# Decoder layer: where GpSimd makes the feed-forward residual among its small norm operations

### Which function is being tuned?

```python
def _L1_xattn_ref(tgt, memory, ...):        # 64 x 128 tokens of 128 channels, 64 x 77 of context
    ...
    sa = jnp.einsum('bnm,bmc->bnc', attn, v) @ sa_out_w.T + sa_out_b
    x = _ln(tgt + sa, ln1_g, ln1_b)
    ...
    a = jax.nn.softmax(jnp.einsum('bhnd,bhmd->bhnm', qh, kh) / jnp.sqrt(jnp.float32(d)), axis=-1)
    ca = jnp.einsum('bhnm,bhmd->bhnd', a, vh).transpose(0, 2, 1, 3).reshape(Bx, N, Cx)
    x = _ln(x + ca @ mha_out_w.T + mha_out_b, ln2_g, ln2_b)
    ff = jax.nn.relu(x @ lin1_w.T + lin1_b) @ lin2_w.T + lin2_b
    return _ln(x + ff, ln3_g, ln3_b)
x = x + jnp.tanh(g_xattn[1]) * _L1_xattn_ref(_layernorm(x, axis=-1), ctx_1024, ...)
```

### What does the change do?

In GpSimd's list `residual2(k - 3)` and `norm(1, k - 1)` change places. Both stay between the same two pairs of gathers.

```diff
                         if on(k):
                             fetch(0, k, 1)
+                        if on(k - 1):
+                            norm(1, k - 1)
                         if on(k - 3):
                             residual2(k - 3)
-                        if on(k - 1):
-                            norm(1, k - 1)
                         if on(k):
                             fetch(1, k, 1)
```

### What did one profiled run look like?

One profiled execution on the slowest core, in us unless ns is written; L12 is line 12 of the kernel. 1 busy time (PEld: TensorE's weight loads), 2 busy tenths in 40 slices (PEclk: granted clock), 3 DMA queues, 4 the chain that ended last, 5 costly groups with the idle time before them and its releaser, 6 DMA issues. The chain is left out here.

```text
span 1182.7 us, 23071 instructions
## 1 busy us (share of the span) xinstructions
PE 995.8 (84%) x6273; PEld 746.8 (63%) x6273; DVE 936.7 (79%) x3077; ACT 788.6 (67%) x1702; POOL 596.0 (50%) x686
## 2 busy tenths in 40 slices
PE   5886788888689999924899999999999829999997
PEld 3665667676467888722567666766666527677765
DVE  4996798888667888767898998899888348888885
ACT  3664778666367777713676777777777438888876
POOL 2221587878624444365678888888874321111110
PEclk9998799999789999966899999999999859999999
DMA  3446423222568888621112211122110000000000
GB/s 103 133 125 144 138 81 91 83 89 82 191 191 261 278 281 282 218 60 32 36 35 37 38 37 35 35 39 40 33 29 4 1 1 10 26 20 18 18 27 28
DMA packets 129706, 100.79 MB, mean 85 GB/s; under 512 B 64600, under 2 KB 107392, under 8 KB 129616
## 3 DMA queue, kind: packets, MB, share of 16 engines
q1 hardware_dynamic: 115664, 57.31, 17.7%
q0 software_dynamic: 13952, 42.42, 12.1%
HBM read 43.57 MB, written 30.56 MB: 63 GB/s over the span
## 5 line engine op out<-in xcount | busy, mean ns | idle before, releaser
L2334 POOL DMA_INDIRECT c_yr<-routed_out,homes x128 | 134.9, 1054 | 40.9 <-issue 38.5
L1417 POOL DMA_INDIRECT routed_rows<-b_xnw,b_slots x128 | 125.4, 980 | 46.9 <-issue 35.8
L321 ACT ACTIVATE c_n<-c_y,c_ln_shift,c_ln_rstd 128x128 f32<-128x128 f32 x192 | 79.1, 488 | 46.0 <-POOL c_ln_shift L314 46.0
L1444 POOL TENSOR_TENSOR b_hl<-b_hf,b_hh 128x512 fp32r<-128x512 f32 x40 | 51.6, 1290 | 87.6 <-ACT b_hh L1349 87.6
L312 POOL TENSOR_TENSOR c_ln_rstd<-c_ln_vareps,half_neg 128x4 f32<-128x4 f32 x64 | 67.4, 1053 | 48.5 <-DVE c_ln_vareps L305 48.0
L2776 PE MATMUL d_psH<-d_wkh,d_xl 128*128 128x512 f32 x192 | 89.1, 464 | 0.0
L267 POOL TENSOR_TENSOR lnD_vareps<-lnD_var,eps_tile 128x4 f32<-128x4 f32 x16 | 5.9, 369 | 160.1 <-DVE lnD_var L257 160.1
L2777 PE MATMUL d_psH<-d_wkl,d_xh 128*128 128x512 f32 x192 | 76.6, 399 | 0.0
L2778 PE MATMUL d_psH<-d_wkh,d_xh 128*128 128x512 f32 x192 | 76.5, 398 | 0.0
L2838 ACT ACTIVATE d_hz<-d_sl,d_big,d_hsc 128x512 f32<-128x512 f32 x64 | 51.9, 812 | 25.8 <-DVE d_hsc L2958 25.8
L2098 PE MATMUL c_bA<-c_l2T,c_hT 128*128 128x128 f32 x512 | 62.2, 275 | 0.0
(11 more groups left out here) (397 smaller groups left out, 3295.4 us busy)
## 6 DMA issues: line engine op xcount, KB each, us to landing
b_wc<-b_we POOLq DMA_DIRECT2D x40, 624.0 KB, 4.0
b_xnw<-routed_rows SPq DMA_DIRECT2D x40, 258.0 KB, 3.9
routed_out<-b_yw SPq DMA_DIRECT2D x40, 256.0 KB, 2.6
X<-in_x SPq DMA_DIRECT2D x16, 256.0 KB, 2.9
out_x<-X SPq DMA_DIRECT2D x16, 256.0 KB, 2.3
ctxs<-in_ctx SPq DMA_DIRECT2D x16, 154.0 KB
mski<-in_mask_BxS_if SPq DMA_DIRECT2D x16, 154.0 KB, 3.9
ctxv<-in_ctx SPq DMA_DIRECT2D x16, 154.0 KB
```

Source lines behind the costliest of these rows:

```text
L321: i = act.activation(dst(b), src(b), ACT.Identity, bias=shift_t[:, slot, b:b + 1], scale=rstd_t[:, slot, b:b + 1])
L1417: pool.indirect_dma_start(out=xs, out_offset=bass.IndirectOffsetOnAxis(ap=slots[:, c, g * GB + b:g * GB + b + 1], axis=0), in_=xnw[:, g % ...
L2334: pool.indirect_dma_start(out=yr[:, g % 2, c, b, :], out_offset=None, in_=ys, in_offset=bass.IndirectOffsetOnAxis(ap=homes[:, c, g * GB + ...
```

### How fast was the old version?

| | |
|---|---|
| time, median of 3 runs (lowest, highest) | 1186.91 us (1185.28, 1187.0) |
| the profiled execution, its own time | 1184.37 us |
| its span in the profile | 1182.7 us |
| busy over the span: PE, DVE, ACT, POOL | 84%, 79%, 67%, 50% |
| start of `sum_routed` (L2342) in two rounds that follow each other | 637.78 and 661.61 us |
| POOL's idle times in that round, added | 3.66 us, of which 0.92 and 0.19 us by DVE, the rest at issues |

### What was predicted before the run?

GpSimd was taken to set the decoder layer's round; 0.54 us less in each of 13 rounds made 7 us, somewhat less where another limit holds, giving 1180.5 us, range 1175 to 1186.

### Faster or slower?

Change in run time: -0.74%.

With norm 1 in front of residual2 the kernel takes 1177.85 us (median of 5 runs, 1176.08 to 1180.53) where the kernel before took 1187.0 us (1185.28 to 1187.1) beside it: 0.9926 of the time, with a 95% interval of 0.9911 to 0.9941, so 7.0 to 10.6 us less.

What follows compares the result with a forecast made beforehand.

Steps and rivals of the forecast that it cites:

- That GpSimd sets the round: Decoder layer: a round takes GpSimd 23.83 us, 3.66 of it idle, mostly at issues; VectorE and ScalarE wait on it.
- That residual2 holds VectorE: VectorE's negative mean for norm 1 takes 1.68 us because of residual2; the new order should make it 0.19.
- about 0.7 was forecast: Residual2 may now hold up norm 3's moments on VectorE by about 0.7 us, which VectorE's slack takes.
- The sum of 0.54 us a round: GpSimd from norm 1's start to the next gather: 1.13 + 0.2 + 1.27 + 0.15 = 2.75 us instead of 3.29.
- Thirteen rounds: Thirteen rounds have both steps and gathers: 13 x 0.54 = 7 us, somewhat less where a round has another limit.
- The way to end slower: The 1.68 us is not residual2's doing; GpSimd stands still, 0.9 us lost per round, about 1198.5 us; slower had 0.11.

### Why was the prediction right?

The main cause of the measured gain: in the decoder layer GpSimd's list of operations sets most of the round, and the swap takes some 0.65 us out of that list, from 23.86 to 23.20 us a round. Of that, 0.55 us is one gap: a gather right behind norm 1's shift starts 0.70 us after the shift, while residual2 starts 0.15 us after it and leaves 0.17 us idle in front of the gather. With residual2 moved behind the gather instead, norm 1 as early as in the change, the gap came back: the round was 23.53 us, only 0.33 under before, and the time 0.9968 of that of before, where the change has 0.9926.

- **That GpSimd sets the round** was right but for one stretch. A small product added to its list made the round 0.14 us longer wherever it stood. With VectorE's moments of norm 3 moved a few steps later, residual2 no longer held VectorE for 0.68 us, and yet the round grew by 0.36, since VectorE's sum into X then stretched one of GpSimd's operations by 0.39. But from the sum of gathered rows to norm 0, the round's first norm, the path runs through VectorE. Its rows of before, and GpSimd's at their end:

```profile
639.08 0.69 DVE L2420 TENSOR_TENSOR X<-X,c_yr 128x512 f32<-128x512 f32 x1 [1.16 <-POOL c_yr L2342]
639.69 0.79 DVE L2493 TENSOR_REDUCE c_mx<-c_psS 128x8 f32<-128x616 f32 x1
640.51 0.80 DVE L2501 TENSOR_TENSOR c_sc<-c_psS,c_mx 128x616 f32<-128x616 f32 x1
...
642.61 0.16 DVE L305 TENSOR_SCALAR c_ln_vareps<-c_ln_mv 128x4 f32<-128x4 f32 x1
642.86 1.04 POOL L312 TENSOR_TENSOR c_ln_rstd<-c_ln_vareps,half_neg 128x4 f32<-128x4 f32 x1 [0.92 <-DVE c_ln_vareps L305]
```

VectorE goes from the addition to norm 0's moments without a break, two operations of another group among them, and GpSimd idles some 0.92 us for it in each of the ten rounds. The swap leaves this stretch as it was (5.08 us from the sum's start to norm 0's, before and after). VectorE's moments in front of those two operations is a change that no run here tried.

- **That residual2 holds VectorE** was right: norm 1's negative mean fell from 1.68 to 0.35 us, and norm 3's rose from 0.19 to 0.85 (0.66 more, where about 0.7 was forecast), to end within 0.03 us of residual2's end. But not all of the 1.68 us was residual2's. The operation starts 0.37 us ahead of residual2, inside a gather. In a run of the kernel before with two waits left out, where it starts as that gather ends, it takes 1.34 us. In the changed kernel it is the gather with which it ends, so 0.35 and not the 0.19 of the forecast, and norm 1 starts 1.04 us behind the gather's start where residual2 started 0.98 us behind it. The hold's direct price was small: norm 1's wait of 0.19 us behind residual2 is gone, and the gather has a wait of 0.17 there instead.
- **The sum of 0.54 us a round** left out a term: norm 3's shift. Before, it ran into VectorE's sum into X:

```profile
659.69 0.68 DVE L2556 TENSOR_TENSOR X<-X,c_o 128x512 f32<-128x512 f32 x1
...
660.09 0.34 POOL L314 TENSOR_TENSOR c_ln_shift<-c_ln_negmean,c_ln_rstd 128x4 f32<-128x4 f32 x1
660.38 1.26 POOL L2350 TENSOR_TENSOR c_r<-c_n,c_rows 128x512 f32<-128x512 f32 x1
```

It took 0.34 us, and residual1 started 0.29 us behind it. After, VectorE starts that sum 0.39 us behind norm 3's power instead of 0.73, is through with it before the shift, and the step is 0.15. This fits the two negative means, 1.87 us together before and 1.20 after, so by this reading the 0.14 is VectorE's share in the gain. With the forecast's terms at 0.52 as measured (0.55 + 0.03 - 0.06), it makes 0.66.

- **Thirteen rounds** have the steps, but not all of them gain. It is 0.65 us in ten rounds and 0.74 in the first that has residual2 (24.59 to 23.85 us). The second gains nothing (23.08 and 23.14 us). The last one with gathers gains 0.17, as its sum waits 0.43 us for the gathered rows to land. Together that is 7.4 us from the first sum of gathered rows to the last, beside the 7 forecast: a larger term and fewer rounds offset each other, which is luck. The timed runs differ by 9.15 us (7.0 to 10.6); no row accounts for the 1.8 us above 7.4, which lie within the interval.
- **The way to end slower**, that the 1.68 us was VectorE's own and GpSimd would stand still ahead of norm 1, did not come in the steady rounds, where the trace puts no idle time there down to VectorE. It did come, smaller, in the first two rounds with residual2, where GpSimd idled 0.39 and 0.58 us for norm 1's moments; in the second that took the gain of the gap:

```profile
605.97 1.05 POOL L312 TENSOR_TENSOR c_ln_rstd<-c_ln_vareps,half_neg 128x4 f32<-128x4 f32 x1 [0.58 <-DVE c_ln_vareps L305]
```

What the gap consists of was not in the prediction, which took it from the row as it stood. The kernel before with the two waits of the later gathers left out, order kept, had 0.35 us where it had 0.70: half of the gap is the gather's two waits on semaphores. Its round was 23.50 us and its time 0.997 of that of before. A gather behind an added small product that waits for nothing also starts after 0.35 us, with both waits in place. The reading that fits both is that GpSimd goes through the waits ahead of a gather while an earlier operation still runs, and cannot behind norm 1's shift, which is itself held until the power is done; residual2 gives it 1.27 us to do so. That reading is argued; the two durations are shown.

### What carries over to other kernels?

On an engine whose list sets the pace, read the starts, not the busy times: the busy share of GpSimd was 50% before and after. Then look for the stretch in which that engine itself waits (0.92 us a round here), as another engine sets the pace there. A long operation whose result nobody awaits can hide the cost of a DMA issue with waits of its own, if it stands between that issue and a short operation that waits: 0.55 us a round here. A wait that an earlier one on the same engine already covers can be left out, which gained 0.36 us a round here; the two changes together were not run. Whenever an order changes, look for what each long operation of VectorE and GpSimd meets on the other: half of an expected gain of 0.70 us a round was lost to that in one run here, and in another the round grew by 0.36.

### What did the runs show of the hardware?

VectorE and GpSimd held each other, both ways, but not in every pair of operations. VectorE's 128x4 product with a constant took 1.34 us instead of 0.19 under GpSimd's 128x512 product, 1.68 where it started 0.37 us earlier inside a gather, and 0.35 where the gather alone was in its way. Under VectorE's 128x512 sum of two tiles in SBUF (0.69 us) GpSimd's 128x4 power took 1.43 us instead of 1.04, and its 128x4 product 0.67 instead of 0.19. Where the power came first it did not hold VectorE up: the same sum of VectorE, begun 0.39 us after the power (657.78 and 657.39), took its 0.68 us beside it. VectorE's reductions were not lengthened by GpSimd (0.78 to 0.80 us in every round read).

The Trainium skill, page "SBUF — State Buffer", section "Who interferes with whom", says that the two share a pair of ports as an exclusive lock, which a VectorE `tensor_scalar` whose operands meet certain conditions, or a `tensor_tensor` with both inputs in SBUF against a GpSimd operation that reads SBUF, can take, that the second one waits until the first is through, and that `tensor_reduce` does not take part on this chip. The traces agree for the 128x512 operations and for the reductions, with the numbers above. They do not for the power: a sum with both inputs in SBUF ran at its full pace beside it, so a lock for the whole of the first operation is not what happened there.

A gather issued by GpSimd started 0.70 us after the start of a 128x4 operation that had waited, and 0.35 us after it without its two semaphore waits. With both waits it started 0.35 us after the start of a 128x4 operation that waits for nothing, and 0.15 to 0.17 us behind the end of a 128x512 operation.
